# Eight pairs of products on a constant tile ahead of TensorE's first real product

## The chip, the cores and the metric

One core of one Trainium2 chip runs the whole program in one launch. The metric is the device time of that launch in microseconds (us); lower is better. The core has five engines that run side by side: TensorE (PE in the profile, its weight loads PEld), VectorE (DVE), ScalarE (ACT), GpSimd (POOL) and SyncE (SP), whose queue issues the DMA transfers here.

## The reference

Two transformer layers on `x` of 4 blocks x 256 rows x 256 columns, with a context of 4 x 256 x 64. Each layer is a cross-attention and a feed-forward part, and every part takes the layer-normalised `x` and adds its result to it:

```
# layer 0, attention (per block)
kv   = ctx @ W_k.T + b_k
out  = einsum('ij,jd->id', ln(x), kv)
sim  = einsum('id,jd->ij', out, kv) / 16
x   += softmax(ln(sim) * gamma + beta)
# layer 0, feed-forward: silu(x@w_gate) * (x@w_up), two of every four kept, @ w_down
# layer 1, attention: 16 heads on folded weights, rotary keys, softmax, output weights
# layer 1, feed-forward: router over 32 experts in 8 groups, 8 dense expert products
```

Only the first lines matter for the change: the keys and values `kv` of the context, the first layer norm, and the two products of layer 0's attention.

## The kernel before, in words

The kernel is written engine by engine. Each engine's block holds small helper functions and, after them, a list of calls written out by hand; an engine runs its list strictly in that order, and semaphores (`wait_ge`) hold an instruction until another engine or a DMA has done its part. TensorE's list sets the order of all products.

`x` is worked in four blocks `b` of 256 rows (two tiles of 128). For the start of the program the lists do this:

- SP (line 254 on) issues `x` of block 0, the context `ctxA` and the weights `WkA` (65 rows each, lines 257 and 258), `x` of block 1, the identity, and then all other weights, one after the other.
- TensorE's list begins with `kv_product(0)` (line 1473): four products of 65 rows with 128 columns, held by the semaphore `ld_kv` until `ctxA` and `WkA` have landed. Then `kvT_product(0)` (line 1467, 512 columns), `ln_transpose(0)` (line 1460, four transposes of the normalised block 0), `kv_product(1)`, `kvT_product(1)`, and `out_product(0)` (by the helper `three`, line 1443). Further on come `ln_transpose(1)`, `sim_product(0)` (line 1494), and folds of layer 1's weights (`fold`, lines 1513, 1527, 1538, 1550) between the blocks' steps.
- Operands of type `F32` are multiplied as full 32-bit floats: each product of the code shows as two matrix records in the trace. That is so for `kv_product`, `kvT_product` and the folds. `three` and `sim_product` use pairs of high and low parts of type `F32R`, one record for each product.
- ScalarE copies each result out of PSUM as a high part (`KVH`, `XH`, `KTH`, `outS`), VectorE takes the low part (`KVL`, `XL`, `KTL`), and the next product waits for both.
- VectorE gathers the statistics of a block (line 899), GpSimd works out the reciprocal deviations (lines 392 and 393 for `x`, 402 to 405 for `sim`), VectorE or ScalarE normalises (lines 911, 511), TensorE transposes. GpSimd's list begins with a memset of `half`, which the reciprocals need (line 382).

From the feed-forward part of layer 0 on, TensorE's list interleaves products of several blocks, so that it always has some work.

Of the kernel before, what the change touches and what calls it, by code (L numbers as in the profile page):

```python
# [24 lines left out]
P = 128  # L25
# [39 lines left out]
def two_layers(nc, ins, out):  # L65
    with ExitStack() as ctx:
        def sb(name, shape, dt=F32, stack=ctx):
            return stack.enter_context(nc.sbuf_tensor(name, shape, dt))

        def sem(name):  # L70
            return ctx.enter_context(nc.semaphore(name))

        def overlay(*sets):

            def size(spec):
                n = 2 if spec[2] == BF16 else 4
                for k in spec[1][1:]:
                    n *= k
                return n
            most = max(sum(map(size, s)) for s in sets)  # L80
            tiles = {}
            for i, s in enumerate(sets):
                stack = ExitStack() if i < len(sets) - 1 else ctx
                for spec in s:
                    tiles[spec[0]] = sb(*spec, stack=stack)
                if stack is not ctx:
                    stack.close()
                elif (pad := most - sum(map(size, s))) > 0:
                    sb(f"pad_{s[0][0]}", [P, pad // 4], F32)
            return tiles  # L90
# [56 lines left out]
                     [("onehot", [P, NG, NE], F32), ("pgrp", [P, NG, NE], F32),  # L147
                      ("prob", [P, 2, NE], F32), ("left", [P, NE], F32), ("psel", [P, NE], F32)])
        WkA = sb("WkA", [P, P])
        r7 = overlay([("kT", [P, NB * S], F32), ("kTrot", [P, NB * S], F32)],  # L150
                     [("KRL", [P, NB * S], F32R), ("KRH", [P, NB * S], F32R)])
        kT, kTrot, KRL, KRH = r7["kT"], r7["kTrot"], r7["KRL"], r7["KRH"]
# [27 lines left out]
        bank = ctx.enter_context(nc.psum_tensor("bank", [P, 8, 512], F32))  # L180
# [36 lines left out]
            sem(k) for k in ("m_hi", "m_lo", "g_ready", "u_ready", "r_max", "r_exp", "m_silu", "m_act",  # L217
                             "at_ready", "at_out", "dn_ready", "x_out"))

        dn_hi, dn_lo, at_lo = sem("dn_hi"), sem("dn_lo"), sem("at_lo")  # L220

        WHm = WH[:, 0:2 * WM].rearrange("p (t c) -> p t c", t=2)
# [20 lines left out]
        def ln_bank(n):  # L243

            return 6 if n in LN_STEPS.values() else 7
# [124 lines left out]
        def _(pool):  # L370
            step = [0]

            def link(ins_):
                step[0] += 1
                ins_.then_inc(pool_step, 1)
                pool.wait_ge(pool_step, step[0])

            def mark(ins_):
                step[0] += 1
                ins_.then_inc(pool_step, 1)  # L380

            link(pool.memset(half[:], -0.5))

            def ln(n):
# [1052 lines left out]
        def _(pe):  # L1437
            def three(dst, pairs):
# [5 lines left out]
                        n += 1  # L1444
                return last

            def ln_transpose(n):
                if n == 0:
                    pe.wait_ge(ld_id, 16)
                pe.wait_ge(ln_norm, n + 1)  # L1450
                if n in LN_STEPS.values():

                    pe.wait_ge(ctx_out, next(u for u in LN_STEPS if LN_STEPS[u] == n) // 2 - 1)
                elif n == 14:
                    pe.wait_ge(o_out, 2 * NB)
                elif n >= 1:
                    pe.wait_ge(ln_lo, n)
                for it in range(TT):
                    for t in range(2):
                        last = pe.transpose(bank[:, ln_bank(n), t * S + it * P:t * S + (it + 1) * P], XN[:, it, t * P:(t + 1) * P], ident[:, :])  # L1460
                last.then_inc(ln_T, 1)


            def kvT_product(c):
                if c == 0:
                    pe.wait_ge(ld_kv, 32)
                pe.matmul(bank[:, c, :], WkA[0:65, :], ctxA[0:65, c * 512:(c + 1) * 512], start=True, stop=True).then_inc(kvT_ready, 1)  # L1467

            def kv_product(c):
                if c == 0:  # L1470
                    pe.wait_ge(ld_kv, 32)
                for g in range(4 * c, 4 * c + 4):
                    last = pe.matmul(bank[:, 2 + c, (g % 4) * P:(g % 4 + 1) * P], ctxA[0:65, g * P:(g + 1) * P], WkA[0:65, :],  # L1473
                                     start=True, stop=True)
                last.then_inc(kv_ready, 1)
# [237 lines left out]
            def moe_down(t):  # L1713
# [11 lines left out]
                    last = pe.matmul(bank[:, 6, 0:D], aTL[t % 2][:, c, :], dnH[:, c, :], start=False, stop=(c == 5))  # L1725
                last.then_inc(dn_ready, 1)

            kv_product(0)
            kvT_product(0)
            ln_transpose(0)  # L1730
            kv_product(1)
            kvT_product(1)
            out_product(0)
            ln_transpose(1)
            sim_product(0)
            fold("G0")
            out_product(1)
            fold("G1")
            ln_transpose(2)
            fold("N0")  # L1740
            sim_product(1)
# [278 lines left out]
```

## Time and profile before

| what | us |
|---|---|
| median of 3 runs | 337.84 (337.67 to 338.39) |
| the profiled execution's own time | 338.52 |
| its span, first to last instruction | 336.7 |
| TensorE busy | 320.5 (95% of the span) |
| VectorE, ScalarE, GpSimd busy | 241.9, 188.2, 105.6 |

The profile has a page of totals, a chain of waits (followed back from the last instruction, so that each piece was released by the one before it), a timeline of instructions by engine, and tables of busy time by stretch with the granted TensorE clock (1.00 is 2.4 GHz, 0.50 is 1.2 GHz). Matrix records overlap, since products are pipelined: the distance between two starts is what a product costs in a row of products, and the duration of one record is longer than that. The profiled execution took 0.68 us more than the median; durations below are from it.

### The profile page before, as it was taken

Reading aid. Unit: us, or ns where it says so; the run is one execution under the profiler, and the core shown is the slowest. Engines: PE = TensorE matmul, PEld = TensorE weight load, DVE = VectorE, ACT = ScalarE, POOL = GpSimd, SP = SyncE. Lnnn points to the kernel's source line nnn. Section 1 sums busy time; section 2 is a strip of 40 time slices with the busy share of each in tenths; the row PEclk is TensorE's granted clock in tenths of the full one; section 3 lists DMA queues with packets and bytes.
Section 4 is the critical chain, followed back from the end, with each engine's and each line's share of the span. In section 5 each row is a group of like instructions: output and inputs, shape, how many; then the busy total and the mean of one; then the engine's idle time right before and its main releaser. Section 6 shows DMA issues by size and latency. Waiting matters only on the chain.

```text
span 336.7 us, 6761 instructions
## 1 busy us (share of the span) xinstructions
PE 320.5 (95%) x2412; PEld 279.8 (83%) x2412; DVE 241.9 (72%) x578; ACT 188.2 (56%) x493; POOL 105.6 (31%) x229
## 2 busy tenths in 40 slices
PE   4965999999999999999999999999999999999995
PEld 2734899988999998888887878887788789999995
DVE  2587965795697599578756687857777557777864
ACT  2457796343413435377766867448765804567640
POOL 1144311200202071687557474347434500100000
PEclk9967799999999999999999999999999999999999
DMA  6999960000000200015400000000000000010001
GB/s 190 276 309 275 360 229 0 3 0 2 1 2 0 58 23 2 0 44 126 109 13 1 2 1 2 2 0 3 0 3 0 3 0 2 0 34 16 18 23 39
DMA packets 14958, 18.27 MB, mean 54 GB/s; under 512 B 5836, under 2 KB 11405, under 8 KB 14798
## 3 DMA queue, kind: packets, MB, share of 16 engines
q1 hardware_dynamic: 14926, 17.85, 18.4%
q8 instruction: 19, 0.31, 0.4%
q14 instruction: 13, 0.11, 0.1%
HBM read 16.80 MB, written 1.05 MB: 53 GB/s over the span
## 4 chain that ended last, share of the span: by engine, by line
PE 88%; DVE 5%; POOL 2%; ACT 2%; issue 1%; DMA 1%; SPq 0%; POOLq 0%; ACTq 0%
PE bank L1443 31%; PE bank L1640 9%; PE bank L1659 9%; PE bank L1669 8%; PE bank L1627 8%; PE bank L1590 6%; PE bank L1722 3%; PE bank L1460 2%; PE bank L1550 2%; PE bank L1725 2%; PE bank L1709 2%; PE bank L1473 1%; PE bank L1527 1%; PE bank L1513 1%; PE bank L1467 1%
## 5 line engine op out<-in xcount | busy, mean ns | idle before, releaser
L430 POOL TENSOR_SCALAR P<-P,rowrcp 128x256 f32<-128x256 f32 x128 | 59.6, 485 | 60.6 <-DVE rowrcp L1072 60.3
L617 ACT ACTIVATE P<-bank,negmax 128x256 f32<-128x256 f32 x128 | 58.9, 481 | 16.5 <-DVE negmax L1076 8.2
L1076 DVE TENSOR_REDUCE negmax<-bank 128x4 f32<-128x1024 f32 x32 | 38.7, 1215 | 4.5 <-PE bank L1627 4.0
L1443 PE MATMUL bank<-XH,WH 128*128 128x256 f32 x128 | 38.6, 302 | 0.0
L1443 PE MATMUL bank<-XH,WL 128*128 128x256 f32 x128 | 36.5, 286 | 0.0
L1443 PE MATMUL bank<-XL,WH 128*128 128x256 f32 x128 | 36.5, 285 | 0.0
L1640 PE MATMUL bank<-ident,P 128*128 128x128 f32 x256 | 34.0, 276 | 0.0
L609 ACT ACTIVATE PT<-bank 128x512 f32<-128x512 f32 x32 | 19.4, 608 | 23.2 <-PE bank L1640 23.2
L1640 PEld LDWEIGHTS bank<-ident,P 128*128 128x128 f32 x256 | 28.4, 140 | 3.8 <-issue 1.5
L1659 PE MATMUL bank<-PT,KVN 128*64 128x256 f32 x256 | 31.2, 385 | 0.0
L1590 PE MATMUL bank<-wd,hb 128*128 128x256 f32 x128 | 28.7, 381 | 0.7 <-DVE hb L1010 0.7
L1067 DVE COPY PT<-bank 128x512 f32<-128x512 f32 x32 | 21.9, 685 | 10.3 <-PE bank L1640 10.1
L1669 PE MATMUL bank<-NN,ctx 128*128 128x256 f32 x128 | 29.0, 380 | 0.0
L1590 PEld LDWEIGHTS bank<-wd,hb 128*128 128x128 f32 x128 | 23.9, 190 | 4.1 <-DVE hb L1010 0.9
L617 ACT ACTIVATION_READ_ACCUMULATOR P<-bank,negmax 128x1 f32 x128 | 27.3, 213 | 0.0
L1443 PEld LDWEIGHTS bank<-XH,WH 128*128 128x128 f32 x128 | 24.9, 194 | 2.2 <-issue 1.8
L1669 PEld LDWEIGHTS bank<-NN,ctx 128*128 128x128 f32 x128 | 23.8, 190 | 3.0
L1659 PEld LDWEIGHTS bank<-PT,KVN 128*64 128x64 f32 x256 | 17.0, 136 | 9.6 <-issue 2.1
L1443 PEld LDWEIGHTS bank<-XH,WL 128*128 128x128 f32 x128 | 24.9, 194 | 0.0
L1443 PEld LDWEIGHTS bank<-XL,WH 128*128 128x128 f32 x128 | 24.8, 194 | 0.0
L1443 PE MATMUL bank<-WH,XH 128*128 128x384 f32 (+1 forms) x64 | 22.8, 356 | 0.0
L1443 PE MATMUL bank<-WH,XL 128*128 128x384 f32 (+1 forms) x64 | 21.8, 341 | 0.0
(145 smaller groups left out, 780.1 us busy)
## 6 DMA issues: line engine op xcount, KB each, us to landing
stage<-in_wgu SPq DMA_DIRECT2D x4, 512.0 KB, 11.1
woT<-in_woT SPq DMA_DIRECT2D x4, 512.0 KB, 9.8
wq<-in_wq SPq DMA_DIRECT2D x4, 512.0 KB, 13.8
kcqT<-in_kcqT SPq DMA_DIRECT2D x4, 384.0 KB, 11.7
stageM<-in_gup SPq DMA_DIRECT2D x16, 96.0 KB, 2.5
X<-in_x SPq DMA_DIRECT2D x4, 256.0 KB, 6.1
wd<-in_wd SPq DMA_DIRECT2D x1, 1024.0 KB, 17.5
out_x<-X SPq DMA_DIRECT2D x8, 128.0 KB, 1.7
```

Of the source, the lines that this page charges most:

```text
L430: last = pool.tensor_scalar(Pb[u % 2][:, h, :], Pb[u % 2][:, h, :], rowrcp[:, u % 4, h:h + 1], 1.0, ALU.mult, ALU.mult)
L609: act.activation(PT[v // 2 % 2][:, 1, :, (v % 2) * P:(v % 2 + 1) * P], bank[:, 5, :].rearrange("p (h s) -> p h s", h=4), ACT.Copy).then_in ...
L617: last = act.activation(Pb[u % 2][:, h, :], bank[:, 2 * (u % 2) + h // 2, (h % 2) * S:(h % 2 + 1) * S], ACT.Exp, bias=negmax[:, u % 4, h:h ...
L1067: dve.tensor_copy(PT[v // 2 % 2][:, 0, :, (v % 2) * P:(v % 2 + 1) * P], bank[:, 4, :].rearrange("p (h s) -> p h s", h=4)).then_inc(pt_out0, 1)
L1076: dve.tensor_reduce(negmax[:, u % 4, :], bank[:, 2 * (u % 2):2 * (u % 2) + 2, :].rearrange("p a (h s) -> p (a h) s", h=2), AX.X, ALU.max, ...
L1443: last = pe.matmul(dst, a, m, start=(n == 0), stop=(n == 3 * len(pairs) - 1))
L1590: last = pe.matmul(bank[:, 6, it * D:(it + 1) * D], hb[(2 * b + j // 4) % 4][:, j % 4, it * P:(it + 1) * P], wd[:, j, :], start=(j == 0), ...
L1627: last = pe.matmul(bank[:, 2 * (u % 2) + j, p * S:(p + 1) * S], q[b % 2][rows, 2 * quad + p, it * P:(it + 1) * P], k[rows, b * S:(b + 1) * S],
L1640: last = pe.transpose(bank[:, 4 + lt, h * P:(h + 1) * P], Pb[u % 2][:, h, lt * P:(lt + 1) * P], ident[:, :])
L1659: last = pe.matmul(bank[64 * j:64 * j + 64, 6, c * S:(c + 1) * S], KVN[:, 2 * b + lt, :], PT[w % 2][:, lt, 2 * j + c, :], start=(lt == 0), ...
L1669: last = pe.matmul(bank[:, out_bank(b, it), 0:D], ctxT[b % 2][:, pr, it * P:(it + 1) * P], NN[:, pr, :], start=(pr == 0), stop=(pr == NP - 1))
L1722: pe.matmul(bank[:, 6, 0:D], actT[t % 2][:, c, :], w[:, c, :], start=(c == 0 and w is dnH), stop=False)
```

## The change

A tile `spare` of 128 x 128 floats is set to 1.0 by GpSimd, ahead of the memset of `half`. TensorE's list gets eight calls of `keep_busy` ahead of `kv_product(0)`; each multiplies `spare` by itself twice, into the first 128 columns of PSUM bank 6, and nothing reads that result. The first waits for the memset. All other instructions and their order stay.

```
+        spare = sb("spare", [P, P])
...
+        dummy_set = sem("dummy_set")
...
+            pool.memset(spare[:], 1.0).then_inc(dummy_set, 1)
             link(pool.memset(half[:], -0.5))
...
+            def keep_busy(n):
+
+                if n == 0:
+                    pe.wait_ge(dummy_set, 1)
+                for _ in range(2):
+                    pe.matmul(bank[:, 6, 0:P], spare[:, :], spare[:, :], start=True, stop=True)
...
+            keep_busy(0)
+            keep_busy(1)
...
+            keep_busy(7)
             kv_product(0)
             kvT_product(0)
             ln_transpose(0)
```

## Rows read from the trace of the kernel before

**Rows 1.** The page: busy totals, and shares of the chain that ended last.
```profile
PE 320.5 (95%) x2412; PEld 279.8 (83%) x2412; DVE 241.9 (72%) x578; ACT 188.2 (56%) x493; POOL 105.6 (31%) x229
...
PE 88%; DVE 5%; POOL 2%; ACT 2%; issue 1%; DMA 1%; SPq 0%; POOLq 0%; ACTq 0%
```

**Rows 2.** Chain of waits, 0 to 45 us: start us, us, what.
```profile
1.77 3.23 DMA WkA<-in_WkA
5.00 0.04 issue
5.05 2.07 PE bank L1473 x8
7.12 1.71 PE bank L1467 x2
8.83 0.85 PE bank L1460 x4
9.68 1.71 PE bank L1473 x8
11.39 1.71 PE bank L1467 x2
13.10 1.29 PE bank L1443 x6
14.39 0.02 issue
14.41 0.39 ACT outS L537
...
15.31 1.24 PE bank L1494 x4
...
16.57 0.77 DVE st6s L944 x2
...
31.98 1.11 PE bank L1460 x4
```

**Rows 3.** Timeline of PE, 0 to 45 us: start us, us, instruction.
```profile
13.11 0.41 PE L1443 MATMUL bank<-XH,KVL 128*128 128x256 f32 x1
13.32 0.41 PE L1443 MATMUL bank<-XL,KVH 128*128 128x256 f32 x1
...
16.12 0.41 PE L1494 MATMUL bank<-KTL,outS 128*128 128x256 f32 x1
...
19.67 0.28 PE L1443 MATMUL bank<-XH,KVL 128*128 128x256 f32 x1
19.78 0.28 PE L1443 MATMUL bank<-XL,KVH 128*128 128x256 f32 x1
...
36.30 0.41 PE L1443 MATMUL bank<-XH,WL 128*128 128x256 f32 x1
36.51 0.41 PE L1443 MATMUL bank<-XL,WH 128*128 128x256 f32 x1
```

**Rows 4.** Busy time by stretch: each engine's us (records), granted clock, DMA share, GB/s.
```profile
10.00:15.00 5.00, 5.00 (x19) 3.79 (x18) 2.40 (x6) 1.39 (x4) 0.55 (x1) 1.00 1.04 268
...
36.00:37.00 1.00, 1.00 (x7) 1.00 (x6) 0.94 (x4) 1.00 (x2) 0.91 (x3) 0.50 1.02 328
...
38.00:39.00 1.00, 1.00 (x14) 0.93 (x13) 0.84 (x2) 0.39 (x2) 0.79 (x3) 1.00 0.99 406
```

**Rows 5.** Timeline of POOL, start of the program.
```profile
0.73 0.10 POOL L382 MEMSET half<- 128x2 f32 x1 [0.29 <-POOLq L2013]
4.75 0.19 POOL L392 TENSOR_SCALAR var_eps<-mv 128x2 f32<-128x2 f32 x1 [3.93 <-DVE mv L902]
```

**Rows 6.** Groups by line and shape, POOL, whole span: busy us, mean ns, idle before.
```profile
L430 POOL TENSOR_SCALAR P<-P,rowrcp 128x256 f32<-128x256 f32 x128 | 59.6, 485 | 60.6 <-DVE rowrcp L1072 60.3
```

**Rows 7.** The tile X: DMA issues and landing, VectorE's and ScalarE's reads.
```profile
L264 SPq DMA_DIRECT2D X<-in_x x4: 401/448/1816, 0.7 to 7.2; - x4
...
DMA to landing us min/median/max: 2.8/6.1/9.1
```

More of the change, by code:

```diff
@@ L1726, in moe_down @@
                 last.then_inc(dn_ready, 1)
+            keep_busy(0)
+            keep_busy(1)
+            keep_busy(2)
+            keep_busy(3)
+            keep_busy(4)
+            keep_busy(5)
+            keep_busy(6)
+            keep_busy(7)
             kv_product(0)
```

## The prediction
> **What bounds the kernel now.** I read the page first, then the chain of waits over the first 45 us, then TensorE's timeline beside the table of clocks. On the page [rows 1] TensorE is busy for 95% of the span, and 88% of the chain that ended last is TensorE's. So whatever delays TensorE near the start, without idle time behind it on the chain to take the delay up, is paid in full at the end; and whatever makes it faster there is earned only as far as the next wait. The chain [rows 2] shows which it is. It begins with the landing of `WkA`: TensorE can't start its first real product before 5.05 us. From then on it runs without a pause to 14.39 us: `kv_product(0)` 2.07, `kvT_product(0)` 1.71, four transposes 0.85, `kv_product(1)` 1.71, `kvT_product(1)` 1.71, `out_product(0)` 1.29. Each piece is on the chain. ScalarE's `outS` takes over 0.02 us later, then TensorE's `sim_product(0)` for 1.24 us, then the statistics on VectorE; by way of GpSimd and ScalarE the chain comes back to TensorE at 31.98 us, and after that TensorE hardly leaves it. No DMA but that of `WkA` is on this part of the chain.
>
> The second thing to see is the pace. The table of stretches gives a granted clock of 1.00 for 10 to 15 us [rows 4], but the products tell otherwise. Those of `out_product(0)`, 256 columns each, start 0.21 us apart and show 0.41 us, and those of `sim_product(0)` at 16.12 us still show 0.41 [rows 3]. Just those figures come back at 36.3 us, where the table reads 0.50 [rows 3, 4], whereas the same products at 19.67 us show 0.28 and start 0.11 apart [rows 3]. I take it that the 1.00 in the first stretch is only the lack of a clock record there, and that TensorE runs at 1.2 GHz from its first product to after 16.12 us. So the stretch of 9.34 us from 5.05 to 14.39 is at half speed. The question of the change is whether products that run while TensorE would be waiting lift the clock before that stretch.
>
> **The change, part by part.**
>
> *The memset of `spare`.* It stands where GpSimd now sets `half`, which begins at 0.73 us [rows 5]. Its price isn't in the trace. From below, the memset of two columns takes 0.10 us [rows 5]; from above, a pass of GpSimd over 256 columns, which also reads, takes 0.485 [rows 6]. For 128 columns I take the middle, 0.30. With 0.05 for the semaphore (hand-overs in the chain take 0.02 and 0.04, [rows 2]) TensorE's first dummy starts at 1.08 us; by the two bounds at 0.88 and 1.27. The delay of `half` costs nothing: GpSimd is idle for 3.93 us until 4.75, and nothing needs `half` before.
>
> *The sixteen dummies.* Each is a 32-bit float product of 128 columns, as in `kv_product`, where four products of the code are eight records [rows 2]. So the sixteen are 32 records. The second `kv_product` takes 1.71 us for its eight, 0.214 for one; the first, which starts on a waiting engine, takes 2.07. The dummies have 128 rows in place of 65; the transposes, with 128 rows and 128 columns, cost the same 0.21 (0.85 for four, [rows 2]). At this pace 32 dummies and the 8 records of `kv_product(0)` behind them take 2.07 + 32 x 0.214 = 8.92 us from the first start: `kv_product(0)` ends at 1.08 + 8.92 = 10.00 us in place of 7.12. That is 2.88 us late (2.68 to 3.07 by the memset's bounds).
>
> *What the dummies hide behind.* Of their time, 3.97 us (1.08 to 5.05) lie where TensorE waited for `WkA`, and are free. The rest pushes real work back. Nothing behind it takes the delay up: the six steps from 5.05 to 14.39 follow each other without a gap, and what comes after them is released by their results. The transposes' input is ready well ahead, for TensorE's list is busy until 8.83 us when they come. VectorE, ScalarE and GpSimd do the same work later, and no transfer is made to wait, as SP's list waits for TensorE nowhere in this stretch; weights only get more time to land. PSUM bank 6 and `spare` are used by nobody else so early. So at an unchanged clock the end comes 2.88 us later.
>
> *What the clock may give back.* If the dummies lift it, every record behind costs half, 0.107 in place of 0.214. Between no gain at all and all 9.34 us at 2.4 GHz, that is 0 to 4.67 us. What the trace says of it: from 5.05 to 14.39 us TensorE is busy without a gap, longer than the dummies will last, and the clock is still at its lower level at 16.12 us [rows 2, 3]. Almost all of that work is 32-bit float products, the kind the dummies are. It rises only after `out_product(0)` and `sim_product(0)`, which use the other type. Between 37 and 38 us, too, it rises behind a stretch of products of that other type [rows 3, 4]. So I take a gain of 0, the end that this row is nearest to. Left open is that `kv` has 65 rows and the dummies 128.
>
> The Trainium skill, "TensorE: Matmul & The Clock Gate", Part 1 (The HAM clock gate), says that the array starts throttled, that sustained activity releases it, and that it judges by how busy TensorE has recently been. By that alone the dummies would lift the clock, and the sum would be that of the first rival below. Row and rule differ: 9.34 us without a gap didn't do it here, so the sum goes by the row.
>
> **The sum.** 2.88 us on top. Against the profiled execution, whose own time is 338.52 for a span of 336.7, that is 341.40; that execution lay 0.68 above the median, so against the median of 337.84 it is **340.7 us**. Where the clock rises later in the program may shift with the work; the three runs shown differ by 0.72 us, and I take as much either way for it. That gives 339.9 to 341.7 for this case alone, with the memset's bounds.
>
> **The rivals.** About 0.2% (0.68 us) is what a measurement of this kernel can tell from no change.
>
> *First rival, faster: the dummies lift the clock.* For it speaks that they fill all 128 rows, which `kv` doesn't, and that nothing in the trace shows 32-bit products of 128 x 128 as the first work after a pause. Against it speaks the stretch without a rise. If the clock rises with the first dummy, the 32 take about half of 7.2 us and end before `WkA` lands; no delay, and the 9.34 us become 4.67: 333.2. If it rises with the last one, the delay of 2.88 stands against the gain of 4.67: 336.1. The middle is 334.6. The transfers would allow it: `x` of all four blocks is issued by 7.2 us and lands at most 9.1 us after its issue [rows 7], so by 16.3, and the later blocks' statistics would wait little. It decides from the point at which the clock rises no later than the dummies end, and the real products then keep it. Chance 0.23.
>
> *Second rival, no difference: it rises and falls back.* The dummies lift the clock at their end, but the 65-row products behind them don't hold it, and it falls about halfway to 14.39. Then 2.88 of delay stand against half of 4.67, 2.3: 338.4, within 0.2%. For it speaks that the clock does fall again in this program after short rises (it is at 0.50 at 36 us after the faster pace at 19.67, [rows 3, 4]); against it, that there TensorE had been waiting, which it does not between 5.05 and 14.39. Chance 0.07.
>
> *The forecast, slower: the clock isn't lifted, and the dummies are only in the way.* Chance 0.70.
>
> **How the numbers follow.** The predicted time is the forecast's, 340.7. Chances: faster 0.23, same 0.07, slower 0.70. For the range, the forecast's own 339.9 to 341.7 holds some 0.65; down to 338 the second rival adds 0.07; the upper part of the first, down to 335.0, adds some 0.08. So 335.0 to 341.7 holds 8 in 10.
>
> **What would show it.** In the profile of the changed kernel, the dummies should start near 1.1 us, 0.21 us apart to the last one, and end near 8.3. `kv_product(0)` should end near 10.0, `out_product(0)` near 17.3, and the chain come back to TensorE near 34.9 in place of 31.98. The first products of `out_product(0)` should still show 0.41 us. If the dummies' spacing falls to 0.11 before they end, or `kvT_product(0)` shows half of 1.71, the step on the clock was wrong and the first rival holds. If the spacing stays at 0.21 and the end is not about 2.9 us later, the step on the missing slack was wrong.

## The result, and the profile after

The changed kernel takes 335.94 us (median of 7 runs, 334.65 to 336.36), the kernel before on the same chip 338.20 (337.67 to 338.39): a ratio of 0.9929, 95% interval 0.9912 to 0.9947. It is faster by 0.7%; the forecast was 340.7, slower, and its first rival holds. The profiled execution took 334.88 us for a span of 333.0, so 3.64 less than the profiled one of before. That is more than the 2.26 between the medians; one reason shows in the second profile of the changed kernel, further below.

The timeline of TensorE (start us, us, instruction) answers to [rows 2, 3]:

```profile
0.99 5.61 PE L1455 MATMUL bank<-spare 128*128 128x128 f32 x32 [0.99 <-POOL spare L384]
6.43 1.06 PE L1483 MATMUL bank<-WkA,ctxA 65*128 65x128 f32 x8
7.33 1.02 PE L1477 MATMUL bank<-ctxA,WkA 65*128 65x512 f32 x2
...
11.12 0.28 PE L1446 MATMUL bank<-XL,KVH 128*128 128x256 f32 x1
...
13.03 0.28 PE L1504 MATMUL bank<-KTL,outS 128*128 128x256 f32 x1
15.25 1.12 PE L1523 MATMUL bank<-kcqT,qr 96*64 96x128 f32 x8 [1.94 <-DMA kcqT<-in_kcqT]
...
28.93 1.12 PE L1470 MATMUL bank<-ident,XN 128*128 128x128 f32 x4 [2.94 <-ACT XN L514]
...
31.43 0.41 PE L1446 MATMUL bank<-XH,KVH 128*128 128x256 f32 x1
...
32.52 0.28 PE L1446 MATMUL bank<-XL,WH 128*128 128x256 f32 x1
```

The dummies (line 1455) start at 0.99 us, and their 32 records end at 6.60, not near 8.3. `kv_product(0)` (now line 1483) starts 1.38 us later than before, but at the faster pace: the 256-column products behind it show 0.28 us where before they showed 0.41, and `out_product(0)` ends at 11.40 in place of 14.39. The table of busy time by stretch (the dummies, and the first pause behind the real products) shows where the pace changes (engines as in [rows 4]; the number in brackets behind the first busy time is TensorE's records):

```profile
3.00:4.00 1.00, 1.00 (x7) 1.00 (x6) 0.52 (x2) 0.00 (x0) 0.00 (x0) 1.00 0.92 298
4.00:5.00 1.00, 1.00 (x8) 1.00 (x8) 0.49 (x3) 0.00 (x0) 0.21 (x2) 1.00 1.00 263
5.00:6.00 1.00, 1.00 (x12) 1.00 (x11) 0.28 (x1) 0.00 (x0) 0.69 (x1) 1.00 0.84 201
...
14.00:15.00 1.00, 0.00 (x0) 0.00 (x0) 0.97 (x5) 0.23 (x1) 0.00 (x0) 0.98 1.00 306
15.00:16.00 1.00, 0.75 (x8) 0.72 (x8) 1.00 (x2) 0.00 (x0) 0.82 (x2) 0.50 1.04 381
```

Seven or eight records touch a microsecond up to 5.0, twelve after that: the clock rises from 1.2 to 2.4 GHz within the dummies, shortly before 5 us. It stays there through the real products and falls back at the end of the stretch 14 to 15 us, when TensorE has rested from 13.31. As before the change, the table's 1.00 in the first microseconds can't be a reading of the clock, since the records show the lower pace there.

The chain of waits, 0 to 45 us, has another beginning (compare [rows 2]):

```profile
4.91 7.89 DMA X<-in_x
12.80 0.02 issue
12.82 0.77 DVE st L902 x2
...
13.89 0.77 DVE st6s L947 x2
...
28.93 1.13 PE bank L1470 x4
```

It no longer runs through TensorE's first products. What it shows in their place is the landing of `x` of block 2, at 12.80 us: VectorE reads that block ahead of the statistics of `sim` in its list. Those start at 13.89, 2.68 us earlier than before, and the chain comes back to TensorE at 28.93 in place of 31.98, 3.05 earlier. The rest of this execution's gain, some 0.6 us, comes behind that: products still show 0.41 at 31.43 and 0.28 at 32.52, while before they showed 0.41 up to 36.51 at least [rows 3].

### The profile page after: what moved, and what is told of

It is laid out like the page before. It is cut to its first block, busy times and chain, and to the rows that moved or that the text cites. A ratio compares the mean times of both kernels' runs of the same rounds, so it can differ in the third digit from the quotient of the medians.

```text
span 333.0 us, 6826 instructions
## 1 busy us (share of the span) xinstructions
PE 321.4 (97%) x2444; PEld 281.3 (84%) x2444; DVE 241.8 (73%) x578; ACT 188.3 (57%) x493; POOL 105.7 (32%) x230
## 4 chain that ended last, share of the span: by engine, by line
PE 85%; DVE 5%; DMA 2%; ACT 2%; issue 2%; POOL 1%; SPq 1%; POOLq 0%; ACTq 0%; DVEq 0%
PE bank L1446 30%; PE bank L1650 9%; PE bank L1669 9%; PE bank L1679 8%; PE bank L1637 8%; PE bank L1600 6%; PE bank L1732 4%; DMA X<-in_x 2%; PE bank L1470 2%; PE bank L1735 2%; PE bank L1560 2%; PE bank L1719 2%; PE bank L1537 2%; PE bank L1523 1%; ACT simn L548 1%
```

## The experiments

Ratios are to the kernel before, run on the same chip beside each kernel.

**65 rows in place of 128.** The dummies get the height of the keys' products, and nothing else changes.

```
-                    pe.matmul(bank[:, 6, 0:P], spare[:, :], spare[:, :], start=True, stop=True)
+                    pe.matmul(bank[:, 6, 0:P], spare[0:65, :], spare[0:65, :], start=True, stop=True)
```

> The sixteen dummies multiply 65 of their 128 rows, like the keys' products; count, records and pace stay. Theory A (the dummies lifted the clock because they fill all 128 rows, which the 65-row products of the kernel before did not): the dummies' starts stay 0.21 us apart to the last, kv_product(0) ends near 9.9 us, the transposed keys' product takes 1.71 us, and the time is about 338.2 + 2.8 = 341.0 us. Theory B (any unbroken stream of 32-bit products lifts it, and the kernel before only missed it by its pauses): spacing falls to 0.12 us within the dummies and the time is that of the change, 334.6 to 336.4.

340.70 us (340.46 to 341.48), ratio 1.0078 (1.0062 to 1.0093). TensorE's timeline of this kernel:

```profile
0.99 7.20 PE L1455 MATMUL bank<-spare 65*128 65x128 f32 x32 [0.99 <-POOL spare L384]
7.98 1.91 PE L1483 MATMUL bank<-WkA,ctxA 65*128 65x128 f32 x8
9.68 1.91 PE L1477 MATMUL bank<-ctxA,WkA 65*128 65x512 f32 x2
...
16.73 0.41 PE L1446 MATMUL bank<-XL,KVH 128*128 128x256 f32 x1
...
34.85 1.12 PE L1470 MATMUL bank<-ident,XN 128*128 128x128 f32 x4 [3.68 <-ACT XN L514]
```

The same 32 records take 7.20 us in place of 5.61, and the clock stays at 1.2 GHz through `out_product(0)`. Theory A holds, B falls: this stream has no pause either, and with 65 rows it doesn't lift the clock. The run is also the forecast's own case: `kv_product(0)` ends at 9.89 us (forecast 10.00), the chain comes back to TensorE at 34.85 (34.9), and the time lies 2.77 us above the kernel before run beside it (forecast 2.88). The change itself lies 2.26 below its own. These 5.0 us between the two kinds of dummies are gained by the clock.

**128 rows, half the columns of the array.**

```
+                    pe.matmul(bank[0:64, 6, 0:P], spare[:, 0:64], spare[:, :], start=True, stop=True)
```

> The dummies keep 128 rows but fill only 64 of the 128 columns of the array (a stationary tile of 64 columns). If rows alone decide, the clock rises in the dummies as with the change, and the time is 334.6 to 336.4. If the filled share of the array decides (128 x 64 is nearly the share of 65 x 128), it stays at 1.2 GHz, and the time is about 341 us.

335.41 us (334.93 to 335.82), ratio 0.9921 (0.9904 to 0.9938): as with the change. TensorE's timeline:

```profile
0.99 6.04 PE L1455 MATMUL bank<-spare 128*64 128x128 f32 x32 [0.99 <-POOL spare L384]
6.96 1.16 PE L1483 MATMUL bank<-WkA,ctxA 65*128 65x128 f32 x8
7.95 1.02 PE L1477 MATMUL bank<-ctxA,WkA 65*128 65x512 f32 x2
```

The first `kv_product` starts at 6.96 us and shows the faster pace (the last of its eight records ends 1.16 us after its start; 1.91 at the lower clock). With 128 x 64 of the array in use the clock rises, with 65 x 128 it doesn't. Of these two, the rows made the difference and the columns of the array didn't. No height between 65 and 128 rows was run, so where the difference begins stays open.

**Four pairs in place of eight**, and **sixteen products of the type F32R** with 256 columns each. The second also puts the constant into the tile `MH`, which is still unused then, for want of memory.

```
-            keep_busy(4)
-            keep_busy(5)
-            keep_busy(6)
-            keep_busy(7)
```

> Four pairs in place of eight: 16 records, 0.99 + 0.36 + 16 x 0.214 = 4.8 us at the latest, so they end before WkA lands and delay nothing. If the eight pairs lift the clock by the time they last, beyond 4.5 us, four do not lift it, the 65-row products behind them run as in the kernel before, and the time is 338.2. If four are enough, the whole stretch runs at 2.4 GHz from 5.0 us and the time is about 333 us, below the change by the 1.4 us that its kv_product(0) starts late.

```
-            pool.memset(spare[:], 1.0).then_inc(dummy_set, 1)
+            pool.memset(f32(MH[:, 0, 0:2 * P]), 1.0).then_inc(dummy_set, 1)
...
+                    pe.matmul(bank[:, 6, 0:2 * P], MH[:, 0, 0:P], MH[:, 0, 0:2 * P], start=True, stop=True)
```

> Sixteen dummies of the type F32R with 256 columns, one record each, 0.21 us at 1.2 GHz: they end near 4.8 us, as four pairs do, before WkA lands. If products of this type lift the clock sooner than 32-bit float ones (it rose behind them in the kernel before), the real products start at 5.0 us at 2.4 GHz in most executions, and the time is about 333 us. If only the length of the stream decides, it is as with four pairs; with no lift at all 338.2.

Four pairs: 336.26 us, from 334.39 to 338.87 in 12 runs, ratio 0.9962 (0.9932 to 0.9992). F32R: 337.13, from 335.05 to 339.14 in 12 runs, ratio 0.9969 (0.9942 to 0.9996). Neither median says much, since the executions fall into two groups: with four pairs seven lie between 334.39 and 336.44, four between 338.41 and 338.87, and one at 337.47; with F32R six between 335.05 and 336.09, and six between 338.17 and 339.14. The profile of four pairs is from the faster group (335.35), that of F32R from the slower (338.71). Four pairs, TensorE's timeline:

```profile
0.99 3.78 PE L1455 MATMUL bank<-spare 128*128 128x128 f32 x16 [0.99 <-POOL spare L384]
4.89 1.47 PE L1483 MATMUL bank<-WkA,ctxA 65*128 65x128 f32 x8
6.20 1.02 PE L1477 MATMUL bank<-ctxA,WkA 65*128 65x512 f32 x2
```

F32R, the same view:

```profile
1.09 3.79 PE L1454 MATMUL bank<-MH 128*128 128x256 f32 x16 [1.09 <-POOL MH L383]
5.14 2.08 PE L1482 MATMUL bank<-WkA,ctxA 65*128 65x128 f32 x8 [0.26 <-DMA WkA<-in_WkA]
7.00 1.92 PE L1476 MATMUL bank<-ctxA,WkA 65*128 65x512 f32 x2
...
14.05 0.41 PE L1445 MATMUL bank<-XL,KVH 128*128 128x256 f32 x1
```

In the first the clock rises within `kv_product(0)`, which shows 1.47 between 1.06 and 1.91; in the second, with dummies as long, it doesn't rise before 14.05 us. So the moment of the rise differs, and, taking each group of times for one of these two outcomes, dummies that end before `WkA` lands lift the clock in time in about half of the executions. The type of the product made it no surer (six of twelve, against seven). That F32R products lift the clock and 32-bit ones don't, as the prediction read from [rows 3], is refuted by the 32-bit dummies of the change themselves.

The faster group doesn't reach the 333 us expected, though the real products start at 4.89. VectorE's timeline of the four pairs shows why:

```profile
11.94 0.29 DVE L1023 TENSOR_SCALAR beta<-beta 128x256 f32<-128x256 f32 x1 [1.38 <-DMA beta<-in_beta]
...
13.25 0.75 DVE L902 BATCH_NORM_STATS2 st<-X 128x6 f32<-128x256 f32 x2 [0.56 <-DMA X<-in_x]
```

VectorE waits for `beta` and then for `x` of block 2. The chain of this run leads through that transfer, which lands at 13.23. The transfers have become the limit. TensorE waits too, for 1.47 us ahead of `sim_product(0)` at 12.74, and these products show 0.41 again.

**These loads first.**

```
             ident_load()
-            w_load(0)
-            gain_load()
             x_load(2)
+            gain_load()
+            w_load(0)
             qr_load(0)
```

> The changed kernel, with SP's loads of x of block 2 and of gamma and beta moved ahead of the first weight load. Theory C (behind the faster start the next limit is the landing of x of block 2, which the changed kernel's chain shows from 4.91 to 12.80 us): the landing leaves the chain, VectorE's statistics of sim start about 0.3 us earlier than at 13.89 us, and the time falls by about 0.3 us, to 335.6. Theory D (that wait is a coincidence and something else binds): no change from 335.9, or slower because the weights land later.

> The same order of loads in the kernel before, without dummies. Theory C: nothing is gained, since x of block 2 lands at 13.5 us there and is first read at 15.29; 338.0, within 0.2%. Theory D: a gain or loss like that of the run with dummies would show that the order of loads acts by itself.

With the change: 334.57 us (334.16 to 335.70), ratio 0.9909 (0.9892 to 0.9925). Without dummies: 337.77, ratio 1.0005 (0.9993 to 1.0018). The chain with the change:

```profile
0.98 5.54 PE bank L1455 x32
6.53 0.91 PE bank L1483 x8
...
12.32 0.76 DVE st L902 x2
...
13.38 0.77 DVE st6s L947 x2
...
28.50 1.11 PE bank L1470 x4
```

The landing has left the chain, which begins with the dummies, and the statistics of `sim` start 0.51 us earlier. The place that theory C named is right for an execution like the one shown above, and without dummies the order of loads changes nothing that can be told. Where the clock rises later, as in the run with half the columns (first real product at 6.96 us), the landing isn't on the chain even in the old order. For the size, both kernels were run once more, side by side.

> The changed kernel once more, beside the two that follow, so that they are compared on one chip: 335.0 to 336.4.

> The changed kernel with the loads of x of block 2, gamma and beta moved ahead of the first weight load, once more. Theory C (the landing of x of block 2 binds behind the dummies): 0.3 to 1.0 us below the changed kernel's median of this call. Theory D: equal to it.

335.84 (335.26 to 336.60; ratio 0.9938, 0.9919 to 0.9958) against 335.51 (333.95 to 336.29; ratio 0.9917, 0.9891 to 0.9942). The median is 0.33 lower, as at least expected. By the ratios the new order is worth 0.7 us both times (0.9909 against 0.9929, 0.9917 against 0.9938), but the intervals overlap both times, so a gain isn't shown. The executions of the new order fall apart again: three from 333.95 to 334.86 and three from 336.16 to 336.29.

The profiles of these two runs show one thing that moves the time from execution to execution. TensorE's timeline of the changed kernel, in an execution of 335.84 us, near its median:

```profile
0.99 5.19 PE L1455 MATMUL bank<-spare 128*128 128x128 f32 x32 [0.99 <-POOL spare L384]
...
29.06 1.12 PE L1470 MATMUL bank<-ident,XN 128*128 128x128 f32 x4 [3.69 <-ACT XN L514]
...
34.24 0.41 PE L1446 MATMUL bank<-XL,WH 128*128 128x256 f32 x1
```

In the profile of the new order, an execution of 336.29 us, the same dummies take 6.64 us in place of 5.19: the clock rises later in them. In the one shown the chain comes back at 29.06, almost as in the execution of 334.88 (28.93), but products show 0.41 up to 34.24, where that one showed 0.28 from 32.41 on. The next four transposes, which start at 45.47 before the change and at 41.75 in the execution of 334.88, start at 42.69 here: 0.94 later, and the end is 0.96 later. So at 29 us both profiles are 2.9 to 3.05 us ahead of the kernel before; what is added or lost behind that goes with the moment at which the clock rises there, and that moment differs between executions of the same kernel.

**Six pairs**, with the loads in the new order.

> Six pairs and the new order of loads. The dummies end near 6.5 us at 1.2 GHz, by 5.5 to 6 us when the clock rises within them, so the real products start 0.4 to 1.5 us earlier than behind eight pairs. Theory E (the lift comes at a moment that differs between executions, within the eight pairs always and within four in about half): six pairs are lifted in most executions, these take 334 to 335, the rest about 339.5; median near 334.8. If more than a quarter stay at 1.2 GHz, six pairs are too few.

335.03 us (333.80 to 335.79 in 6 runs), ratio 0.9911 (0.9891 to 0.9931). No execution shows the time of an unlifted one, and the time can't be told from that of eight pairs. But the profile shows little to spare:

```profile
6.26 1.36 PE L1483 MATMUL bank<-WkA,ctxA 65*128 65x128 f32 x8
```

At 1.36, between 1.06 and 1.91, the clock rises only within `kv_product(0)`, behind the six pairs; six executions can't rule out one that it misses.

**Twelve pairs.**

> Twelve pairs in place of eight. All theories have the clock up by the end of eight pairs, so the 16 further records cost 0.12 us each and only delay: kv_product(0) starts 1.9 us later than with eight pairs; of that the wait for x of block 2 takes up some 0.3 to 0.6 us. So 1.3 to 1.6 us above the changed kernel's median of this call, about 337.3. If the time does not rise, something else than the start of the real products binds.

337.45 us (336.32 to 338.38), ratio 0.9980 (0.9966 to 0.9994), 1.61 above the changed kernel run beside it. TensorE's timeline:

```profile
0.98 7.97 PE L1455 MATMUL bank<-spare 128*128 128x128 f32 x48 [0.98 <-POOL spare L384]
8.79 1.06 PE L1483 MATMUL bank<-WkA,ctxA 65*128 65x128 f32 x8
9.68 1.02 PE L1477 MATMUL bank<-ctxA,WkA 65*128 65x512 f32 x2
```

The real products have the same pace as with eight pairs and only start later. At 0.12 us each the 16 further records take 1.9 us; with 1.6 paid, as expected, pairs behind the rise cost nearly their full time.

**More dummies in two later pauses.**

```
             sim_product(0)
+            for n in range(4):
+                keep_busy(8 + n)
             fold("G0")
...
             ln_transpose(3)
+            for n in range(4):
+                keep_busy(12 + n)
             ln_transpose(4)
```

> As the run with the new order of loads and eight pairs, and four more pairs each at TensorE's two idle places behind: after sim_product(0), and ahead of the fifth transposes. If the clock falls there because TensorE rests, it now stays at 2.4 GHz through them, 16 records take 1.8 us in pauses of 1.9 and 2.9 us, and the products behind (28.9 to 32 us at 1.2 GHz in the changed kernel) run at 0.28 us: 1.5 to 3 us faster, 333 to 334. If the extra products get in the way of real ones instead, slower than 335.6.

With the loads in the new order: 334.74 us (333.63 to 335.76), ratio 0.9907 (0.9884 to 0.9929), no gain on the run without them (334.57). TensorE's timeline:

```profile
13.46 1.95 PE L1455 MATMUL bank<-spare 128*128 128x128 f32 x16
...
17.50 0.28 PE L1446 MATMUL bank<-XL,KVH 128*128 128x256 f32 x1
...
19.83 1.12 PE L1470 MATMUL bank<-ident,XN 128*128 128x128 f32 x4 [1.08 <-ACT XN L514]
...
30.28 0.39 PE L1504 MATMUL bank<-KTH,outS 128*128 128x256 f32 x1 [0.28 <-DVE outS L938]
```

and the chain of the same kernel, 0 to 37 us:

```profile
27.66 0.69 DVE XL L922
...
29.79 0.43 DVE outS L938
...
30.98 0.69 DVE XL L922
31.67 0.68 DVE st6s L947 x2
...
35.26 0.70 DVE simn L955
```

The extra records cost nothing that can be told, and the products around 17 and 30 us run at 2.4 GHz as meant (at 19.83 the clock has fallen once more). But TensorE then waits for VectorE's `outS` at 30.28, and the chain runs from 27.66 to past 35 us along VectorE, with GpSimd and ScalarE behind its statistics. Here TensorE's pace is no longer what ends last; of the expected 1.5 to 3 us nothing is left.

## Why the prediction was wrong

- **The step that failed is the gain of the clock, taken as 0**, "the end that this row is nearest to". The row was the stretch from 5.05 to 14.39 us without a rise [rows 2, 3]. It was read rightly, but carried over to products that differ in a thing which the prediction named and left open: most of that stretch, 7.20 of 9.34 us, works on 65 rows, the dummies on 128. The run with 65-row dummies gives the forecast's time; with 128 rows the clock rises. The term measured 4.4 us in the profile: from `kv_product(0)` to the end of `out_product(0)` TensorE takes 4.97 us in place of 9.34.
- **The reason offered, the type of the product, was wrong.** 32-bit products lift the clock, and F32R products did so no more surely. The rises that it read from [rows 3, 4] come behind products which are of the other type and on all 128 rows at once, so these rows fitted the height as well as the type.
- **The terms for the delay held where the clock stays low.** The memset took 0.20 us, not 0.30, and the first dummy starts at 0.99, not 1.08; in the 65-row run the chain came back to TensorE 2.87 us later than before (forecast 2.88). By its own terms (2.68 to 3.07, and 0.72 either way) this case's range is 339.8 to 341.6 and not 339.9 to 341.7; nothing turns on that.
- **The missing slack** was right on the way up, but not on the way down: `x` of block 2, which the prediction let wait "little", became the limit at 12.80 us. TensorE's `sim_product(0)` ends 3.2 us earlier than before, the statistics behind it start only 2.68 earlier.
- **The first rival** gave 333.2 to 336.1 and decided at a rise no later than the dummies' end. It came as stated; the profiled execution (334.88) lies near its middle, the median (335.94) at its late end. That the median falls into the stated range, 335.0 to 341.7, is no merit of the forecast: the range reached down there for the sake of this rival.
- **The second rival** fell: the clock stayed at 2.4 GHz through the 65-row products, and on to the pause at 13.31 us. This isn't proof that such products hold it for long: they ran from 6.43 to 10.42, with 128-row transposes between, and before the change the clock was still up at 19.67 us [rows 3] behind a pause of 2.20.
- **The rule weighed against the row.** The Trainium skill, "TensorE: Matmul & The Clock Gate", Part 1 (The HAM clock gate), says that sustained activity releases the throttle. The change's 128-row dummies agree with it; 7.20 us of 65-row dummies, and the keys' products behind them, did not release it. The prediction had taken a row that is mostly about work on 65 rows as the refutation of the rule.

## What to carry to other kernels

Where a chain begins with TensorE waiting for a transfer and its first products show the duration of the lower clock, products on a constant tile in that wait can pay, even when they run past the transfer's landing: here 1.38 us of delay bought 4.4 us on the stretch behind it. Give them all 128 rows (with 65 the time rose by 2.8 us), and as many as reach the rise in most executions, no more: four pairs were too few in about half, six came just in time in the one profile, twelve cost 1.6 us more than eight. Before one kind of product is taken as proof that another will not lift the clock, compare their rows as well as their time, and look which transfer or engine is next, since it caps what the clock gives.

## What the runs showed of the hardware that was not expected

- 32 records of 128 rows lifted the clock before they ended in each of five profiles; 32 of 65 rows, 7.20 us long, didn't; with 128 rows and half of the array's columns it rose too.
- The same kernel's executions differ in when the clock rises: four pairs gave 334.39 to 338.87 us, and the same 32 dummies take from 5.19 to 6.64 us in the five profiles that have them.
- 65-row products, which didn't lift the clock in 7.20 us [rows 2], ran through at 2.4 GHz once it was up: `kv_product` showed 1.06 us and `kvT_product` 1.02 both times, from 6.43 to 10.42. Whether they would hold it longer isn't shown.
